# Routing logits computed with experts along the partitions, and turned by VectorE, in a one-core attention and mixture-of-experts kernel

**Profile.** How to read it: one execution, slowest core, us unless ns; L and a number is a source line. 1 busy time by engine, 2 the same in 40 slices (tenths; PEclk the granted TensorE clock), 3 DMA queues, 4 the chain that set the end, 5 groups by cost and what they waited for, 6 DMA issues and landing times.

```text
span 252.3 us, 3877 instructions
## 1 busy us (share of the span) xinstructions
PE 243.7 (97%) x1175; PEld 201.3 (80%) x1175; DVE 179.5 (71%) x356; ACT 137.5 (54%) x275; POOL 129.7 (51%) x120
## 2 busy tenths in 40 slices
PE   7999999997999999999999999999999999999992
PEld 2787988975888888888888888888888888888792
DVE  3889878788798668586666559976666565666676
ACT  5586761734665564485545445555555555545432
POOL 1812241434657555536566537656564747565522
PEclk9999999999999999999999999999999999999998
DMA  7999910174000000003620000110000000000002
GB/s 218 359 423 425 430 58 3 37 197 109 3 1 0 0 3 0 0 0 93 186 68 0 1 3 0 43 42 0 0 0 0 0 0 0 0 0 0 0 3 83
DMA packets 8405, 17.58 MB, mean 70 GB/s; under 512 B 2504, under 2 KB 5192, under 8 KB 7624
## 3 DMA queue, kind: packets, MB, share of 16 engines
q1 hardware_dynamic: 7816, 16.76, 19.1%
q10 hardware_dynamic: 576, 0.66, 0.8%
HBM read 16.23 MB, written 1.18 MB: 69 GB/s over the span
## 4 chain that ended last, share of the span: by engine, by line
PE 82%; DVE 9%; ACT 3%; DMA 3%; issue 2%; SPq 0%; POOL 0%; DVEq 0%
PE psum L441 48%; PE psum L430 30%; DMA turned<-comb_rows 1%; DMA comb_rows<-comb_turned 1%; PE psum L456 1%; PE psum L631 1%; DVE y_sb L1140 1%; DVE split L1244 1%; DVE zL L1082 1%; DVE glu L1268 1%; ACT turned L815 1%; ACT zH L752 1%; ACT y_sb L764 1%; DVE kv L1100 1%; PE psum L640 1%
## 5 line engine op out<-in xcount | busy, mean ns | idle before, releaser
L362 POOL TENSOR_TENSOR guL<-w_raw,guH 128x512 fp32r<-128x512 f32 x48 | 64.6, 1347 | 79.8 <-ACT guH L828 79.8
L441 PE MATMUL psum<-zH,guH 128*128 128x512 f32 x192 | 75.2, 392 | 0.0
L441 PE MATMUL psum<-zH,guL 128*128 128x512 f32 x192 | 74.8, 389 | 0.0
L430 PE MATMUL psum<-split 128*128 128x512 f32 x270 | 69.2, 391 | 1.3 <-ACT split L854 0.9
L1244 DVE TENSOR_TENSOR split<-glu,split 128x512 fp32r<-128x512 f32 x47 | 47.4, 1009 | 25.5 <-ACT split L854 25.3
L430 PEld LDWEIGHTS psum<-split 128*128 128x128 f32 x270 | 50.3, 188 | 12.7 <-POOL split L366 1.3
L441 PE MATMUL psum<-zL,guH 128*128 128x512 f32 x192 | 59.2, 389 | 0.0
L366 POOL TENSOR_TENSOR split<-w_raw,split 128x256 fp32r<-128x256 f32 x47 | 49.8, 1059 | 16.4 <-ACT split L833 16.4
L828 ACT CAST guH<-w_raw 128x512 fp32r<-128x512 f32 (+1 forms) x48 | 29.8, 621 | 29.3 <-PE psum L441 29.3
L854 ACT CAST split<-glu 128x512 fp32r<-128x512 f32 x47 | 29.2, 621 | 27.3 <-DVE glu L1254 24.3
L441 PEld LDWEIGHTS psum<-zH,guH 128*128 128x128 f32 x192 | 36.0, 188 | 7.8 <-issue 0.5
(11 more groups left out here) (136 smaller groups left out, 213.5 us busy)
## 6 DMA issues: line engine op xcount, KB each, us to landing
w_raw<-in_ffn_w SPq DMA_DIRECT2D x6, 1536.0 KB, 16.6
turned<-comb_rows SPq DMA_DIRECT2D x12, 128.0 KB, 3.1
kv<-comb_rows SPq DMA_DIRECT2D x12, 128.0 KB, 3.0
w_att<-in_w_qkvo SPq DMA_DIRECT2D x3, 256.0 KB, 5.1
x_sb<-in_x SPq DMA_DIRECT2D x3, 256.0 KB, 4.6
out<-att SPq DMA_DIRECT2D x6, 128.0 KB, 1.8
turned<-comb_rows SPq DMA_DIRECT2D x8, 64.0 KB, 2.2
kv<-comb_rows SPq DMA_DIRECT2D x8, 64.0 KB, 2.2
```

The source lines that it names most:

```text
L362: nc.gpsimd.tensor_tensor(guL[:, j, :], w_raw[:, c, 0:GU], guH[:, j, :], ALU.subtract).then_inc(guL_ready, 1)
L430: return nc.tensor.matmul(dst, lhs, rhs, start=start, stop=stop)
L441: mm = nc.tensor.matmul(dst, a, right[second], start=start and n == 0, stop=stop and n == last)
```

**Timings so far.**

| what | value |
|---|---|
| profiled execution: time, span of the core | 254.09 us, 252.3 us |
| PE (matmul) busy | 243.7 us, 97% |
| DVE busy | 179.5 us, 71% |
| ACT, POOL busy | 137.5 us, 129.7 us |
| mean granted clock of TensorE (1 is full) | 0.997 |
| PE idle between 36 and 70 us, by what ended it | 0.9 us ACT L854, 0.4 us DVE L1244 |
| PE idle between 96 and 116 us | none in the list of waits |
| median from issue to landing of the 64 KB reads of `comb_rows` | 2.2 us |

**Task.**

```python
x = x + layernorm(attention(layernorm(x)))          # linear attention, 16 heads
z = layernorm(x)
logits = z @ gate_w.T                               # 512 x 32 a batch
probs = softmax(logits); top_w, top_i = top_k(probs, 8)
top_w = top_w / top_w.sum(-1)                       # comb: 512 x 32, zero but for 8 experts a token
o[e] = (silu(z @ gate_proj[e]) * (z @ up_proj[e])) @ down_proj[e]   # 32 experts, inner size 96
x = x + layernorm(sum_e comb[:, e] * o[e])
```

**Modification.** The logits of a batch are computed transposed: the gate weights (32 columns) are the stationary operand and 512 tokens stream by, so that experts lie on 32 partitions. Three pairs of parts are used (high-high, high-low, low-high) and not four. `choose` no longer adds two halves; four transposes take 32 partitions by 128 tokens each from PSUM into one quadrant of `logits`. Token q*128 + 32t + i then lies in partition 32q + i of tile t, and the store writes 128 tokens in a row.

```diff
-        low_logits = sb("low_logits", [P, BATCHES, TILES, EXPERTS])
...
-                sp.dma_start(comb_rows[b].rearrange("e (t q i) -> q e t i", t=TILES, q=4),
-                             comb_turned[:, b, :].rearrange("p (t i) -> p t i", t=TILES)).then_inc(comb_stored, 16)
+                sp.dma_start(comb_rows[b].rearrange("e (q f) -> q e f", q=4), comb_turned[:, b, :]).then_inc(comb_stored, 16)
...
-                for t in range(TILES):
-                    for n, (z, k) in enumerate(itertools.product((zH, zL), range(KD))):
-                        mm = product(bank(BANK_LOGITS[b])[:, 2 * t * EXPERTS:2 * (t + 1) * EXPERTS],
-                                     z[:, b, k, t * P:(t + 1) * P], gw[:, k, :], n == 0, n == 2 * KD - 1)
+                high, low = slice(0, EXPERTS), slice(EXPERTS, 2 * EXPERTS)
+                for n, ((w, z), k) in enumerate(itertools.product(((high, zH), (high, zL), (low, zH)), range(KD))):
+                    mm = product(bank(BANK_LOGITS[b])[0:EXPERTS, :], gw[:, k, w], z[:, b, k, :], n == 0, n == 3 * KD - 1)
                 mm.then_inc(logits_psum, 1)
...
-                halves = bank(BANK_LOGITS[b])[:, 0:2 * TILES * EXPERTS].rearrange("p (t h e) -> p h t e", t=TILES, h=2)
-                v = own(nc.vector.tensor_copy(low_logits[:, b], halves[:, 1]))
-                dve.wait_ge(dve_local, v)
-                v = own(nc.vector.tensor_tensor(logits[:, b], halves[:, 0], low_logits[:, b], ALU.add))
+                for q in range(4):
+                    v = own(nc.vector.transpose(logits[32 * q:32 * (q + 1), b].rearrange("p t e -> p (t e)"),
+                                                bank(BANK_LOGITS[b])[0:EXPERTS, q * P:(q + 1) * P]))
                 dve.wait_ge(dve_local, v)
```

**Outcome.** Change in run time: +0.53%.

The changed kernel takes 255.54 us (median of 7 runs, 255.32 to 256.16) against 254.15 us before: a ratio of 1.0053 with a 95% interval of 1.0042 to 1.0063. It is slower by 1.4 us, where 1.3 us less was forecast. The profiled execution has a span of 253.6 us against 252.3 us.

A forecast was written before the change was run, and what follows sets the result against it. PE was taken as the bound, without a stop from about 62 us to the end. Batch 0's weights 0.85 us earlier plus 0.41 us of batch 1's matmuls gave about 1.3 us less: 252.85 us, 251.9 to 253.9 in 8 of 10 cases.

The forecast's parts named there:

- For batch 1, inside the dense stretch, all 0.41 us should count: Routing of batch 1: six matmuls instead of sixteen take 0.41 us less on PE, all of it off the kernel's time.
- never stops: From about 62 us to the end PE has no wait, so a gain must cut matmul time or start that stretch earlier.
- A loss of 0.3 us: Batch 0's routing on VectorE: four transposes, estimated at 0.9 to 1.0 us, replace copy and add of 0.64 us.
- A gain of 1.15 us: Store of batch 0's routing weights: 1.9 to 2.1 us with 512-byte pieces, against 3.15 us with 128-byte pieces.
- 0.85 us was forecast: Batch 0: routing weights arrive some 0.85 us earlier, from the store's gain less the transposes' loss; PE's wait covers this.
- The attention projections of batch 1, delayed by about 0.2 us, eat none of it: After batch 0's routing: these projections start about 0.2 us later, taking nothing from the 0.85 us gain.
- The matmul time saved at batch 0: Batch 0's routing: 0.41 us less matmul time should not count directly, because PE afterwards waits for VectorE.
- The forecast's slower case: Batch 0: transposes cost 0.5 us each, the store does not shorten, weights come 1.4 us later: 255.1 us; slower by over 0.5%: chance 0.08.

**Why the prediction was wrong.**

**The main cause** of the 1.4 us (255.54 against 254.15 us) is the routing of batch 1, which stands between chunks 13 and 14 in VectorE's order of work. Four transposes of 32 by 128 took 1.34 us up to the next operation where copy and add took 0.64 us. That pushed a subtraction with two SBUF operands behind the start of a GpSimd subtraction, where it took 1.26 us instead of 0.28 us. Chunk 14's multiplication started at 110.14 us instead of 108.72 us, TensorE waited 0.61 and 0.34 us for hidden values, and three chunks together took 1.51 us too long; TensorE had been 0.28 us ahead when they began. With the routing of batch 1 alone put back the kernel took 254.14 us, against 254.13 us for the kernel before beside it; with that of batch 0 alone put back, 255.36 us. With GpSimd's operation held until the routing's subtractions were done, it took 254.43 us; with the transposes of batch 1 one chunk earlier, in VectorE's idle time, 253.97 us.

**"For batch 1, inside the dense stretch, all 0.41 us should count": this step failed, and turned the sign.** It counted the matmul time saved in the routing of batch 1 in full, since TensorE waits for nothing there before the change. TensorE did save it: from its last wait at batch 0 to the `down` matmuls at 107.6 us it took 46.39 us instead of 46.80 us, 0.41 us less. But the forecast put the longer transposes only on batch 0, where TensorE was seen to wait, and took a TensorE that "never stops" as room without limit for VectorE. The room was small. Before the change ScalarE ended the high parts of chunks 14 and 15 at 110.90 and 115.60 us, and the `down` matmuls that read them began at 111.92 and 116.00 us. These can begin 0.14 us behind ScalarE's end, as they did where they waited, so 0.88 us were to spare at chunk 14 and only 0.26 us at chunk 15. VectorE's multiplication for chunk 15 came 7.31 us after the `down` matmuls at 107.6 us (114.87 and 107.56 us) instead of 5.66 us (113.50 and 107.84 us): 1.65 us later. Less the 0.26 us this is 1.39 us, as much as TensorE lost over the two chunks, 0.77 + 0.62 us.

**"A loss of 0.3 us" for four transposes: mis-sized, it was 0.70 us.** The estimate of 0.9 to 1.0 us for the four, less than four times 0.31 us, let them overlap. They stepped by 0.33 us, a whole duration of 0.31 us and a gap, and took 1.34 us. All written into one quadrant (32 partitions; three quarters of the logits were left at zero), the four stepped by 0.20 us, and the kernel took 253.72 us, against 254.12 us for the kernel before beside it. The Trainium skill, in "VectorE: DVE Perf Modes", section "Two Vector instructions with no wait between them", says that an instruction whose output starts in another quadrant than the last output into the same memory starts only when all earlier Vector instructions have finished; this case agrees, with 0.33 us against 0.20 us.

**The collision was not foreseen at all.** Runs show both sides of it: whoever starts first keeps its time. With a VectorE operation on two SBUF operands first, GpSimd's subtraction of 128x512 took 1.68 to 2.00 us instead of 1.29 us; GpSimd first, VectorE's took 1.26 us and ended 0.14 us behind GpSimd's end. VectorE work that followed at once went ahead too: with the transposes in one quadrant, GpSimd's subtraction started at 108.17 us behind one of VectorE's (108.13 us), and the multiplication behind that one (108.33 us) still took its 0.69 us. A multiplication with one operand in PSUM was not touched: with the transposes one chunk earlier it started at 108.60 us, GpSimd's subtraction at 108.59 us, and they took their 0.69 and 1.29 us. The trace of before already held such a collision, at batch 0: a multiplication of VectorE's, 0.69 us elsewhere, started at 54.01 us behind a GpSimd subtraction of 53.69 us and took 1.80 us. The Trainium skill, in "SBUF — State Buffer", section "SBUF: two separate sides", calls the shared pair of ports an exclusive lock, held for a whole instruction, and counts a VectorE instruction with two SBUF inputs among its takers against a GpSimd instruction that reads SBUF; these numbers agree.

**"A gain of 1.15 us" for the store with 512-byte pieces: the direction was right, the size was not.** From its issue to that of the first read it took 2.53 us instead of 3.17 us, 0.64 us less. Against 0.71 us for the transposes at batch 0 this leaves no gain on the way of batch 0's weights, where 0.85 us was forecast.

**"The attention projections of batch 1, delayed by about 0.2 us, eat none of it": wrong too.** They began 0.42 us later, counted from a common starting point, and TensorE waited 0.70 us before them, as VectorE makes the low parts that they read only behind the longer routing. After the change the chain that ended last at batch 0 ran through these projections, and no longer through the store and the reads of the weights. So by this trace weights that came earlier would have gained little more there; no run tests that. The last wait of that stretch ended 23.49 us after the common starting point, against 23.60 us before: 0.1 us remained of the 0.85 us. The matmul time saved at batch 0 went into waits, as forecast.

The forecast's slower case, 255.1 us by weights that come 1.4 us late at batch 0, came near the measured time by chance, as its way was another: batch 0's weights were not late, their first read was issued 11.32 us after the common starting point, against 11.25 us before.

**What to carry to other kernels.**

When the bottleneck engine shows no wait, ask how late the engines that feed it may be at each of its next steps, and add what a change gives to their queues: here 0.9 us were to spare at one chunk and 0.3 us at the next, and a change that took 0.4 us off TensorE put 1.7 us on VectorE (0.7 us of transposes, 1.0 us of collision). A short job may be moved to the feeder's next idle stretch, which undid the whole loss here. Count transposes that go from quadrant to quadrant at their full duration each (0.33 us a step here, against 0.20 us within one).

**What the runs showed of the hardware.**

A transpose on 32 partitions was hardly shorter than one on 128: 32x128 from PSUM took 0.26 to 0.31 us, 128x128 from SBUF 0.31 us. So four small ones cost 1.34 us, or 0.93 us even where they overlapped. And a delay of 0.4 us cost 1.0 us more, as it moved an operation with two SBUF operands from just before to just behind the start of GpSimd's.
